# A macaron block on 8 cores: the order of all instructions planned with longer TensorE times, other durations and other load times

### What is the reference?

```python
def fp4_quant_dequant(x):                       # blocks of 16
    scale = jnp.maximum(jnp.max(jnp.abs(xb), axis=-1, keepdims=True) / 6.0, 1e-12)
    q = _GRID[jnp.searchsorted(_MID, jnp.abs(xb / scale))] * jnp.sign(xb / scale) * scale

def ffn(x, w_gate, w_up, w_down):               # 256 -> 704 -> 256, inputs and weights through fp4
    h = silu(fp4_linear(x, w_gate)) * fp4_linear(x, w_up)
    return fp4_linear(h, w_down)

def mixer(x):                                   # 512 channels, 16 states, convolution of 4 taps
    xn = x * rsqrt(mean(x * x) + EPS) * norm_w
    x_ssm, x_gate = split(xn @ w_in)
    x_act = silu(conv(x_ssm) + conv_b)
    dt_low, B, C = split(x_act @ w_x)
    delta = softplus(dt_low @ w_dt + 2 * b_dt)
    # h[t] = exp(delta[t] * A) * h[t-1] + delta[t] * x_act[t] * B[t];  y[t] = sum over n of h[t] * C[t]
    return ((selective_scan(...) + x_act * D) * silu(x_gate)) @ w_out + x

x = x + 0.5 * ffn(layernorm(x))
x = x + mixer(layernorm(x))
x = x + 0.5 * ffn(layernorm(x))                 # x: 16 x 1024 x 256, float32
```

### Which lines change?

Only `schedule()` changes, so the instructions stay the same and their order on each engine may move. Every TensorE duration in the plan is multiplied by 1.2. Some durations of the other engines are set anew (most go up by 2 to 16%; `first_decay` from 150 to 380 ns, the constants from 1,700 to 2,580 ns; `square` goes down). The loads, which stay in the order in which they are listed, are listed in another order with other issue and landing times: the first tokens stand third, the other tokens stand ahead of the small tensors and of `w_in` and `w_out` (together `small`), which come last. And when two engines could start at the same planned moment, the one whose work has been ready longer goes first, where the engine's name decided until now; that settles who gets the shared port.

```diff
+PE_PACE = 1.2
...
-        steps[key] = (ns, lag, before)
+        steps[key] = (ns * PE_PACE if engine == "PE" else ns, lag, before)
...
-    for part, ns, lag in ((("gate", 0), 60, 4100), (("gate", 1), 120, 4500), (("up", 0), 60, 6000), (("up", 1), 120, 6400),
-                          ((0,), 60, 7800), (("down", 0), 60, 9900), (("small",), 660, 15400),
-                          ((1,), 60, 16800), ((2,), 60, 18200), ((3,), 60, 19600)):
+    for part, ns, lag in ((("gate", 0), 550, 4200), (("gate", 1), 1100, 3600), ((0,), 550, 5500), (("up", 0), 550, 7000),
+                          (("up", 1), 1100, 7000), (("down", 0), 550, 10000), ((1,), 550, 12000), ((2,), 550, 13500),
+                          ((3,), 550, 15000), (("small",), 17500, 5500)):
...
-    step("DVE", 1700, "constants", after=[("ACT", "constants"), ("POOL", "load")])
+    step("DVE", 2580, "constants", after=[("ACT", "constants"), ("POOL", "load")])
...
-        x_step("ACT", 493, "norm", ("POOL", "stats", which, u, group_no), ("PE", "x_turn", i - 2))
+        x_step("ACT", 520, "norm", ("POOL", "stats", which, u, group_no), ("PE", "x_turn", i - 2))
...
-        x_step("POOL", 580, "rescale", x("subtract"))
+        x_step("POOL", 621, "rescale", x("subtract"))
...
-                step("ACT", 350, "tanh_g", i, c, after=[("PE", "gate_up", i, piece - 1), ("DVE", "h_step", i - 1, "silu", c)])
+                step("ACT", 393, "tanh_g", i, c, after=[("PE", "gate_up", i, piece - 1), ("DVE", "h_step", i - 1, "silu", c)])
...
-        h_step("POOL", 1330, "rescale", h("subtract"))
+        h_step("POOL", 1386, "rescale", h("subtract"))
...
-            step("DVE", 150, "first_decay", u, after=[sp(u, 1)])
+            step("DVE", 380, "first_decay", u, after=[sp(u, 1)])
...
-                step("POOL", 2300, "feed", m, half, after=[("SP", "b_fetch", m), product(u, half), ("PE", "turn_h", m - NST, UK - 1)] +
+                step("POOL", 2350, "feed", m, half, after=[("SP", "b_fetch", m), product(u, half), ("PE", "turn_h", m - NST, UK - 1)] +
...
-            now, e = min((max(free[e], min(map(ready, w))), e) for e, w in waiting.items() if w)
+            now, _, e = min((max(free[e], min(map(ready, w))), max(free[e], min(w)[0]), e) for e, w in waiting.items() if w)
```

More of the change, by code:

```diff
@@ L182, in schedule @@
         x_step("DVE", 340, "divide", x("inverse"))
-        x_step("ACT", 307, "size", x("divide"))
+        x_step("ACT", 340, "size", x("divide"))
         x_step("DVE", 340, "add", ("ACT", "x_step", i, "size"))
         x_step("DVE", 340, "subtract", x("add"))
-        x_step("POOL", 580, "rescale", x("subtract"))
+        x_step("POOL", 621, "rescale", x("subtract"))
         step("PE", 221, "x_turn", i, after=[("POOL", "x_step", i, "rescale"), ("PE", "gate_up", i - 1, GU_END),
                                             ("DVE", "ffn_out", i - 3)] + [("ACT", "weight", "gate", 1, "place")] * (i == 0))
-        step("ACT", 270, "x_turn", i, after=[("PE", "x_turn", i)])
+        step("ACT", 312, "x_turn", i, after=[("PE", "x_turn", i)])
         def h_step(engine, ns, part, *after, chunk=None):
@@ L205, in schedule @@
         h_step("DVE", 800, "divide", h("inverse"), ("PE", "h_turn_rest", i - 2))
-        h_step("ACT", 680, "size", h("divide"))
+        h_step("ACT", 718, "size", h("divide"))
         h_step("DVE", 800, "add", ("ACT", "h_step", i, "size"))
         h_step("DVE", 800, "subtract", h("add"))
-        h_step("POOL", 1330, "rescale", h("subtract"))
+        h_step("POOL", 1386, "rescale", h("subtract"))
         step("PE", 434, "h_turn", i, after=[("POOL", "h_step", i, "rescale"), ("ACT", "x_turn", min(i + 2, NTILES - 1)),
                                             ("DVE", "ffn_out", i - 1)] + [("ACT", "weight", "down", 0, "place")] * (i == 0))
-        step("ACT", 480, "h_turn", i, after=[("PE", "h_turn", i)])
+        step("ACT", 525, "h_turn", i, after=[("PE", "h_turn", i)])
         step("PE", 220, "h_turn_rest", i, after=[("ACT", "h_turn", i)])
-        step("ACT", 320, "h_turn_rest", i, after=[("PE", "h_turn_rest", i)])
+        step("ACT", 360, "h_turn_rest", i, after=[("PE", "h_turn_rest", i)])
         for piece in range(len(DOWN_PIECES)):
@@ L247, in mixer_start @@
                      [("DVE", "softplus", 0, "rest")] * (u == 1))
-                step("ACT", 400, "square", u, k, after=[("ACT", "layer_norm", u, k)])
+                step("ACT", 330, "square", u, k, after=[("ACT", "layer_norm", u, k)])
             step("POOL", 930, "rms_norm", u, g, after=[("ACT", "square", u, k)])
@@ L255, in mixer_start @@
         for c in range(KD):
-            use("turn_in", u, c, parts=[(485, [("ACT", "rms_norm", u, len(GROUPS[MIX, u]) - 1)])], readers=[("ACT", 570)],
+            use("turn_in", u, c, parts=[(485, [("ACT", "rms_norm", u, len(GROUPS[MIX, u]) - 1)])], readers=[("ACT", 606)],
                 bank=next_bank())
@@ L273, in mixer_start @@
             use("project_dt", u, d, parts=[(856, [("ACT", "project_x", u), ("ACT", "accumulate", NS * (u - 1) - 1, KEPT[0])])],
-                readers=[("ACT", 1142)], bank=next_bank())
+                readers=[("ACT", 1190)], bank=next_bank())
         if u == 0:
```

### What did one profiled run look like?

The page is one execution under the profiler, slowest core; times in us unless marked ns, Lnnn a source line. Parts: engine busy times, 40 slices in busy tenths (PEclk is TensorE's granted clock), DMA queues, the critical chain, the costliest instruction groups (busy, mean ns, idle before and its releaser), DMA issues.

```text
span 946.1 us, 9728 instructions; the slowest of 8 cores (935.2 to 946.1 us)
## 1 busy us (share of the span) xinstructions
PE 717.8 (76%) x2900; PEld 446.0 (47%) x2900; DVE 823.4 (87%) x1051; ACT 491.3 (52%) x1018; POOL 486.1 (51%) x357
## 2 busy tenths in 40 slices
PE   0269998777867589787766989976668787878997
PEld 0236545433534355553544564453345554455664
DVE  5669889899798999989979989899899999998782
ACT  1735576854745346765734667573355464542231
POOL 1344413833597555764596463457646485642211
PEclk9999998896895789898898999887678998988996
DMA  7200000100000001010001000100100101100000
GB/s 187 67 0 1 1 35 8 38 23 25 23 22 34 23 23 33 13 34 12 23 23 34 23 21 19 30 12 28 34 23 28 34 29 39 28 6 6 11 12 18
DMA packets 20389, 25.65 MB, mean 27 GB/s; under 512 B 5536, under 2 KB 11552, under 8 KB 20336
## 3 DMA queue, kind: packets, MB, share of 16 engines
q1 hardware_dynamic: 20336, 25.02, 9.0%
HBM read 22.79 MB, written 2.23 MB: 26 GB/s over the span
## 4 chain that ended last, share of the span: by engine, by line
PE 41%; DVE 29%; issue 16%; ACT 10%; SPq 2%; DMA 1%; POOL 1%; DVEq 0%; ACTq 0%; POOLq 0%
PE ps L1209 10%; DVE state L1369 9%; PE ps L1145 8%; PE ps L1236 7%; DVE y L1392 6%; PE ps L1155 3%; DVE conv L1315 3%; PE ps L1123 2%; SPq L634 2%; PE ps L1182 2%; ACT ps L968 2%; ACT kept L990 1%; PE ps L1107 1%; PE ps L1130 1%; PE ps L1099 1%
## 5 line engine op out<-in xcount | busy, mean ns | idle before, releaser
L772 POOL TENSOR_TENSOR state<-du,b_sb 128x1024 f32<-128x1024 f32 x128 | 310.4, 2443 | 220.4 <-PE ps L1145 199.7
L1369 DVE TENSOR_TENSOR_SCAN state<-ps,state 128x1024 f32<-128x1024 f32 x128 | 291.5, 2278 | 10.4 <-ACT ps L968 9.9
L1145 PE MATMUL ps<-ident,state 128*128 128x128 f32 x1024 | 190.5, 316 | 123.6 <-DVE y L1392 99.3
L1145 PEld LDWEIGHTS ps<-ident,state 128*128 128x128 f32 x1024 | 134.1, 159 | 230.8 <-DVE y L1392 156.4
L968 ACT ACTIVATE ps<-delta,a_neg 128x511 f32<-128x511 f32 x256 | 167.1, 683 | 138.6 <-DVE state L1369 138.2
L1209 PE MATMUL ps<-wgu,xqT 128*128 128x352 f32 x512 | 183.5, 490 | 15.0 <-ACT wgu L837 9.1
L1392 DVE SCALAR_TENSOR_TENSOR y<-ps,csb,y 128x512 f32<-128x512 f32 x192 | 141.6, 737 | 38.9 <-PE ps L1145 38.1
L1209 PEld LDWEIGHTS ps<-wgu,xqT 128*128 128x128 f32 x512 | 96.3, 203 | 68.6 <-issue 36.0
L1236 PE MATMUL ps<-wd,hqT 128*128 128x256 f32 (+1 forms) x384 | 107.3, 417 | 3.1 <-ACT hqT L1043 3.1
L1236 PEld LDWEIGHTS ps<-wd,hqT 128*128 128x128 f32 (+1 forms) x384 | 74.0, 205 | 34.3 <-issue 18.0
L805 POOL TENSOR_TENSOR hq<-hq,h_scale 128x704 f32<-128x704 f32 x32 | 45.2, 1414 | 80.6 <-DVE hq L545 80.6
(11 more groups left out here) (149 smaller groups left out, 1018.5 us busy)
## 6 DMA issues: line engine op xcount, KB each, us to landing
b_sb<-b_rows SPq DMA_DIRECT2D x64, 256.0 KB, 3.2
tokens<-in_L_attn_x SPq DMA_DIRECT2D x4, 512.0 KB, 8.2
out<-tokens SPq DMA_DIRECT2D x16, 128.0 KB, 1.7
win<-in_L_attn_w_in SPq DMA_DIRECT2D x1, 1024.0 KB, 12.1
y<-in_L_ffn_w_down SPq DMA_DIRECT2D x1, 704.0 KB, 13.1
delta<-in_L_ffn_w_gate SPq DMA_DIRECT2D x1, 512.0 KB, 4.7
du<-in_L_ffn_w_up SPq DMA_DIRECT2D x1, 512.0 KB, 7.9
wout<-in_L_attn_w_out SPq DMA_DIRECT2D x1, 512.0 KB, 12.0
```

Source lines behind the costliest of these rows:

```text
L772: ins = G.tensor_tensor(state[:, m % NST, of, :], du[:, u % 2, of, :], b_sb[:, m % NB, :].unsqueeze(1).to_broadcast([P, ND // 2, UT]), ALU ...
L1145: last = T.transpose(bank(TURNED[k % len(TURNED)])[:, d * P:(d + 1) * P], state[:, m % NST, d, k * P:(k + 1) * P], ident[:, :])
L1369: V.tensor_tensor_scan(flat(state[:, m % NST, of, :]), flat(decay[:, at:at + ND // 2, :]), flat(state[:, m % NST, of, :]), 0.0, ALU.mult, ...
```

### What were the times without the change?

| what | value |
|---|---|
| median of 3 runs | 947.01 us (945.81 to 947.21) |
| the profiled execution's own time | 947.98 us |
| its span on the slowest core (core 6) | 946.1 us; the other cores 935.2 to 942.2 us |
| granted TensorE clock | 0.876 to 0.894 of full speed by core |
| busy: VectorE (DVE) | 823.4 us (87%) |
| busy: TensorE (PE) | 717.8 us (76%) |
| busy: ScalarE (ACT), GpSimd (POOL) | 491.3 us (52%), 486.1 us (51%) |
| the chain that ended last | PE 41%, DVE 29%, issue 16%, ACT 10% |

### Faster or slower?

Run time went down by 1.5%.

| | before | after |
|---|---|---|
| median | 947.11 us (945.81 to 965.61) | 931.97 us (931.0 to 933.65) |
| ratio | | 0.9847, 95% interval 0.9826 to 0.9867 |
| span of the slowest core | 946.1 us | 929.9 us (the others 921.2 to 929.3) |
| granted TensorE clock, by core | 0.876 to 0.894 | 0.884 to 0.891 |

The change makes the kernel 14.5 us faster (1.53% of 947.1), a little over twice the 7 us of the forecast. One run of the kernel before (965.61 us) and a few of the runs further down were over 1.5% longer, at a lower granted clock on some cores; medians in this text count them, ratios leave them out.

A forecast was written before the change was run, and what follows sets the result against it. The prediction took the kernel to be bound by VectorE, busy 823 of 946 us, and by how well TensorE's results reach it. It summed 947 - 5 - 2 = 940 us, range 926 to 954.

The forecast's parts named there:

- The direction, faster: Whole kernel: faster by over 0.2%, at a chance of 0.64, with 940 us predicted.
- The term of the loading stage: Loading stage: tokens issued ahead of small tensors leave the chain, VectorE's quantization of the weights replaces it; 2 us, not 8.
- The term of TensorE's factor: Middle part: a plan knowing TensorE's real load puts other VectorE work into its 65 us of waits; some 5 us back.
- The way to slower: Greedy interleaving packs TensorE into low-clock stretches or leaves feed-forward tiles for the end: 955 us; slower by over 0.2%: 0.25.

### Why was the forecast right in direction and half the size?

**The main cause.** Most of the gain, 10 to 13 of the 14.5 us, is made in the loading stage and the first feed-forward tiles. The old plan held the first loads for landed too early: the first tokens at 8.2 us, which VectorE waited for until 14.9, and the group of small tensors at 16.5 us, whose last one landed at 28.9. ScalarE, which works in order, therefore stood for 7.79 us in front of a step on the constants, and VectorE stood for 5.67 us behind it. With the new list of loads alone (order, issue and landing times) the kernel took 932.66 us (ratio to the kernel before 0.9865) against 931.97 for the whole change (0.9847). With only the early steps (loads, weights, constants, the first feed-forward part's statistics and its first four tiles) in the changed kernel's order it took 936.46 us (0.9897); with the whole change but these steps in the old order, 945.89 (0.9984). With the old order of issue but true landing times it took 939.14 (0.9894). How much of it is the small tensors' landing time and how much the other loads' is not separated: moving only the step on the constants and the issue of the tokens of units 2 to 4 by hand gave 4.1 us.

**The direction, faster: right, but not by its larger term.** The forecast rested on two terms, 5 us from a plan that knows TensorE's longer times and 2 us from the loading stage, both to come back as VectorE's idle time. VectorE's idle time did fall, from 117.7 to 105.5 us (sums of the stages' medians over the cores), and its busy time fell by 3.4 us. But the larger term, run alone, made the kernel slower.

**The term of the loading stage, 2 us: the step that failed.** The forecast saw the chain that ended last run through the issue of small tensors and the late tokens, and assumed that VectorE's quantization of the weights would take the chain's place at once, which left 2 us. By ratios it measured 10 us (the early steps moved into the old kernel) to 13 us (taken out of the changed one). VectorE was not full there: on the slowest core it was busy 36.0 of the 54.8 us before the first gate matmul, which left 18.8 us. Nor did all of that work have to stand in front: in the changed kernel VectorE does 28.4 us of work before the first gate matmul, after 35.6 (medians), and the rest behind it. And the larger wait was not the 0.84 us for tokens which the chain ended on but the 7.79 us for the whole group of small tensors one step earlier, which the forecast did not price.

**The term of TensorE's factor, 5 us: the waits fell as forecast, the price did not hold.** The forecast said that a plan with truer TensorE times would cut VectorE's 65 us of waits for it, and with them the time. They fell to 51 us. But with the new list of loads alone they were still 63.9 us, 38.1 of them on transposed states, and the kernel was 1.35% faster; with the whole change but the early steps in the old order they were 50.1 us, and the gain was 1.5 us, not told from zero. So a middle with 15 us less of these waits was worth next to nothing by itself. The factor has no fixed size either, not even a fixed sign. Alone it made the kernel before slower, 956.84 us: idle time fell by 13.6 us and busy time rose by 19.9 us, and on the slowest core three groups of VectorE's steps alone grew by 20.1 us. More of these steps then ran at a time with GpSimd's (18 of 48 convolution steps, at 1,357 ns, after 6; the others took 746); that this made them longer fits the traces, but no run isolates it. Taken out of the changed kernel it cost some 10 us (942.61 us): that plan put 168 instead of 128 gate and up matmuls in front of the first scan, which came 20.7 us later, and made up half of it behind. As the new list of loads does as well without the factor, what the factor does in the whole change is to win back some 9 us that the other new durations and the new rule for the port cost without it (0.9955 against 0.9865 for the list of loads alone). Each of these kernels is one plan of a greedy planner, so such a price holds for that plan and is no property of the factor.

**The way to slower.** Named was a packing into stretches of low clock, or feed-forward tiles left for the tail, at 955 us. With the factor alone the time was 956.84 us, near that number by luck: the tail did hold 108 recorded gate and up matmuls instead of 88, yet idle time there stayed (30.8 us after 30.2), and what was paid was VectorE's longer instructions, which the forecast had not thought of. The changed kernel's granted clock (0.884 to 0.891 by core) lies within that of before (0.876 to 0.894), so the clock has no visible part in the gain.

### What carries over to other kernels?

- When orders are planned with a model, first put the model's first loads beside the trace. A landing time wrong by 12 us made an in-order engine stand in front of it for 7.79 us. Of a lead won in the early stage between half and all reached the end here: 10.0 of 19.1 us, 9.8 of 13.6, 4.1 of 5.1, and with the new list of loads alone all of 12.6. With the factor in the changed kernel back at 1.0 only 4.3 of 14.8 did, as the middle was planned worse.
- Before an early stage is priced, count the bottleneck engine's idle time in it (18.8 us here) and the work that can go behind it, not only the last wait of the chain.
- Judge an order by idle time and busy time together: a TensorE duration 1.2 times as long in the plan took 13.6 us of idle time away and gave 19.9 us of busy time back.
- A wait that became shorter is no gain until the time shows it: a middle with 15 us less of waits for TensorE was worth 1.5 us by itself.

### What did the hardware show that was not expected?

The same 1,051 VectorE instructions were busy for 804.5 to 843.3 us (sums of the stages' medians over the cores) in nothing but other orders. The scan kept its mean within 2 ns (2,278 to 2,280) in the kernels before, after and with the factor alone, though GpSimd ran beside 111 of its 128 in the kernel before, while `x_scale`, which writes 16 elements per partition, went from 258 to 510 ns. The Trainium skill (GPSIMD Engine Reference, 1. Specifications) has GpSimd's SBUF interfaces "Shared with VectorE (contention with DVE instructions in a 2-port perf mode or with two SBUF inputs)"; the traces agree in that the steps on `conv` and `first_decay`, which read two tensors, grew, and that a `conv` step took 1,357 ns at a time with GpSimd's and 746 otherwise. In which mode `x_scale`, with its one tensor, ran no view shows, and no run here isolates the port.

The issue of the small tensors is itself long, 18.1 us for all of them in the kernel before. In the timeline of the kernel before, two loads of `wx`, 96 KB together, held SyncE's queue longer than three loads of tokens of 512 KB each:

```profile
8.85 8.28 SPq L634 DMA_DIRECT2D wx<-in_L_attn_w_x  x2
...
23.34 2.88 SPq L630 DMA_DIRECT2D tokens<-in_L_attn_x  x3
```

In the kernel after, where the tokens stand ahead, the same loads held it about equally long, so the issue time of a load also depends on where it stands:

```profile
6.65 4.99 SPq L632 DMA_DIRECT2D tokens<-in_L_attn_x  x3
...
14.34 5.24 SPq L636 DMA_DIRECT2D wx<-in_L_attn_w_x  x2
```
